# A decoder layer on one core: the maxima over context and expert rows moved into the first batch's attention tiles

## The chip, the cores and the metric

One core of a Trainium2 chip. The time is the device time of one execution in microseconds (us). Each time of the kernel before is the median of the runs shown beside it.

## The reference

Four batches (B = 4) of 1024 tokens of width 1024 go through three residual steps:

```python
x = x + attn(layernorm(x))                 # causal, 16 heads of 64, 2 key/value heads
x = x + fp8(layernorm(x)) @ fp8(ctx)       # fp8: x * 448 / max|x|, rounded to fp8, scaled back
x = x + ffn(layernorm(x))                  # 16 experts choose 256 tokens each, one shared expert matrix
```

The maximum in `fp8` is one over the whole tensor: no value of `ctx` (4 x 1024 x 1024) can be rounded before the last one has been looked at. The kernel also scales the expert matrix (1024 x 1024) by a power of two that comes from its maximum.

## The kernel before, in words

Tokens are handled in tiles of 128 rows, `NT` = 32 of them, `QT` = 8 a batch. Context has 32 such tiles of rows, the expert matrix `DT` = 8. The program has a **setup**, an **attention** phase over the 32 tiles, a phase for context and router, and a last one for the experts; the change lies in the first two.

**Setup.** Weights are transposed and split into a high and a low fp16 half. Then k, v and, in eight blocks, q of the first half batch are projected: each q block is 24 matmuls on TensorE (L889, L723 to L725), evacuated to `qt` and copied as the high half by ScalarE (L1033, L1039), and its low half is split off by VectorE (`split_q`, L1397). Two PSUM banks alternate; `qt` is single, so a block is evacuated only when the one before is split (L1030). The first scores wait until the last block is split.

**Attention.** Each tile takes its 16 heads in eight pairs. The first four tiles of a batch (short, `NARROW` = 4) handle two heads in one unit; the last four (long) one head a unit, two units a pair. A unit goes through scores (TensorE, L752 to L755), row maximum and bias (VectorE, L1430, L1432), exponentials (ScalarE, L1062), transposes of the probabilities (TensorE, L783 or L787), their high half (ScalarE, L1071 or L1076) and low half (VectorE, L1441 or L1447), and the product with v (L795 to L797). Scores run two units ahead. Between the steps of a unit TensorE is given pieces of other matmuls (`fill`): the next half batch's q, k, v and the output product of the tile before. Each engine's queue is in the order in which the program lists it. At the end of a pair VectorE and ScalarE each work through a list named `extras(p)`, written out by hand by pair number: layer norm of a later tile of x (L1353 to L1378), residuals (L1466), low halves of the output (`o_low`, L1458), statistics of the finished rows (L1472 to L1493), and the two things that the change moves.

**The maxima** (`tile_max`, L1505): a load of 128 rows into one of two buffers `cx` (`load_mag`, L506, on SP's queue), then one reduction of 128 x 1024 on VectorE (recorded at L1270). Load n waits until maximum n - 2 is done. There are 40 (32 context, 8 expert). Before, 24 stand in the setup, three behind each split of a q block (L1601 to L1604), and four in each of the tiles 0 to 3, in pairs 2, 3, 5 and 6 (L1552).

**The scales** (`context_scales`, L1606) come once all 40 are done: two small reductions, a maximum over partitions on POOL (L1861), seven small instructions. Before, they stand at the end of tile 3, and ScalarE waits for them at tile 4 (L1173).

**The rounding of a context tile** (`contexts`, by tile): load into `cx`, scaling on ScalarE in pair 1 (`scale_ctx`, L1103), a bit operation on VectorE in pair 2 (`ctx_magic`, L1510), three passes on POOL (L1846, L1848, L1854), and a store. A second one of the same tile comes in pairs 5 and 6. Before, each tile from 4 to 31 rounds one, and tiles 7, 14, 15 and 23 two.

**SP's queue** in a tile: the second half of the previous output is transposed by DMA (`transpose_o`), then loads for the maxima, the load of x1, the transposes of normalised x, a load of x (L578 to L582), the first half of this tile's output (L583), the store of x1 (L585).

At the end of a batch, in pair 7 of its last tile, the next batch's k is split by VectorE (`split_k`, L1387) before TensorE can make that batch's first scores.

Of the kernel before, what the change touches and what calls it, by code (L numbers as in the profile page):

```python
# [40 lines left out]
NT = B * L // P  # L41
QT = L // P
# [27 lines left out]
def decoder_layer(nc, x, ctx_w, mask, wq, bq, wk, bk, wv, bv, wo, router_w, router_b, expert_w, expert_b, out):  # L70
# [9 lines left out]
    with ExitStack() as ctx:  # L80
# [361 lines left out]
        LAST = B * UNITS - 1  # L442
        doubles = (QT - 1, 2 * QT - 2, 2 * QT - 1, 3 * QT - 1)
        contexts = {}
        for t in range(NARROW, NT):
            n = sum(map(len, contexts.values()))
            contexts[t] = [n, n + 1] if t in doubles else [n]
        MAGS = 24
        final_order = [5, 6, 0, 7, 8, 1, 9, 10, 2, 11, 12, 3, 13, 14, 4] + list(range(15, NT))
# [13 lines left out]
        def _(sp):  # L463
# [84 lines left out]
            load_xa(0)  # L548
            for n in range(MAGS):
                load_mag(n)  # L550

            for t in range(NT):
                b, i = divmod(t, QT)
                if t:
                    transpose_o(t - 1, 1)
                if t < NARROW:
                    per = (NT + DT - MAGS) // NARROW
                    for n in range(MAGS + t * per, MAGS + (t + 1) * per):
                        load_mag(n)
                own = contexts[t] if t >= NARROW else []  # L560
                if b == B - 1 and i == NARROW:
# [22 lines left out]
                if t:  # L584
                    store_x1(t - 1)  # L585
                if t == NARROW - 1:
                    sp.wait_ge(mag_used, NT + DT + 2)
                    load_ctx(0)
# [409 lines left out]
        def _(act):  # L998
# [121 lines left out]
            def attention(t):  # L1120
# [3 lines left out]
                def extras(p):  # L1124
                    if p == 5 and b < B - 1:
                        x_high(t)
                    if t >= NARROW:
                        for k, n in enumerate(contexts[t]):
                            if p == 1 + 4 * k:
                                scale_ctx(n)  # L1130
                    if b == B - 1 and i >= NARROW and p in we_at(i):
                        we_high(2 * (i - NARROW) + we_at(i).index(p))
                    group_end(t * PAIRS + p)
# [38 lines left out]
            for t in range(NT):  # L1172
                if t == NARROW:  # L1173
                    act.wait_ge(ctx_scale, 1)
                attention(t)
# [65 lines left out]
        def _(dve):  # L1241
# [278 lines left out]
            def attention(t):  # L1520
# [4 lines left out]
                def extras(p):  # L1525
# [20 lines left out]
                    if p == 5:  # L1546
                        o_low(t, 0)
                    if t >= NARROW:
                        for k, n in enumerate(contexts[t]):
                            if p == 2 + 4 * k:  # L1550
                                ctx_magic(n)
                    elif p in (2, 3, 5, 6):  # L1552
                        per = (NT + DT - MAGS) // NARROW
                        tile_max(MAGS + t * per + (2, 3, 5, 6).index(p))
                    if b == B - 1 and i >= NARROW and p in we_at(i):
# [45 lines left out]
            for et in range(PAIRS):  # L1601
                split_q(0, 0, et)
                for k in range(3):
                    tile_max(3 * et + k)  # L1604

# [16 lines left out]
            for t in range(NT):  # L1622
                attention(t)
                if t == NARROW - 1:
                    context_scales()
# [182 lines left out]
        def _(pool):  # L1808
# [47 lines left out]
            for t in range(NT):  # L1856
                if t < (B - 1) * QT:
                    inverse_root(t)
                if t == NARROW - 1:
                    pool.wait_ge(amc_ready, 1)  # L1860
                    G.partition_all_reduce(am3r[:], am3[:], P, bass.bass_isa.ReduceOp.max).then_inc(amcr_ready, 1)  # L1861
                if t >= NARROW:
                    for n in contexts[t]:
                        context(n)

# [40 lines left out]
```

## Time and profile before

| what | value |
|---|---|
| median of 3 runs | 2263.49 us (2262.53 to 2264.55) |
| the profiled execution | 2269.93 us |
| its span, first to last instruction | 2268.1 us |
| busy in the span | TensorE 2081.6, VectorE 1853.0, ScalarE 1322.1, POOL 425.0 us |
| first row maximum of attention | 152.12 us |

All times of rows are microseconds from the span's start. PE is TensorE, PEld its weight loads, DVE VectorE, ACT ScalarE, POOL GpSimd, SP SyncE (SPq its queue of DMA issues). A busy TensorE is not TensorE at its peak, as matmuls are pipelined and their ends modelled. In square brackets stands how long the engine was idle before a row and which instruction, by engine, name and line, ended that. PEclk is the granted TensorE clock, 1.00 for 2.4 GHz. From the timeline, tile t of attention begins at: 0 at 152.1, 1 at 186.9, 2 at 230.1, 3 at 268.2, 4 at 312.0, 5 at 360.9, 6 at 414.8, 7 at 472.9, 8 at 551.1 us.

### The profile page before, as it was taken

Reading aid. Unit: us, or ns where it says so; the run is one execution under the profiler, and the core shown is the slowest. Engines: PE = TensorE matmul, PEld = TensorE weight load, DVE = VectorE, ACT = ScalarE, POOL = GpSimd, SP = SyncE. Lnnn points to the kernel's source line nnn. Section 1 sums busy time; section 2 is a strip of 40 time slices with the busy share of each in tenths; the row PEclk is TensorE's granted clock in tenths of the full one; section 3 lists DMA queues with packets and bytes.
Section 4 is the critical chain, followed back from the end, with each engine's and each line's share of the span. In section 5 each row is a group of like instructions: output and inputs, shape, how many; then the busy total and the mean of one; then the engine's idle time right before and its main releaser. Section 6 shows DMA issues by size and latency. Waiting matters only on the chain.

```text
span 2268.1 us, 45698 instructions
## 1 busy us (share of the span) xinstructions
PE 2081.6 (92%) x18372; PEld 1280.0 (56%) x18402; DVE 1853.0 (82%) x3571; ACT 1322.1 (58%) x2866; POOL 425.0 (19%) x313
## 2 busy tenths in 40 slices
PE   4958999998999999889999998999995899999997
PEld 3525656666466666646566664666673454555543
DVE  7757898887788888778888876779997999994469
ACT  5336667776567777666777765577883444442111
POOL 0000012112312222232122131211210000002059
PEclk8979999999999999999999999999998999999999
DMA  7243432223242223224222221124214457431087
GB/s 280 75 148 102 114 94 62 62 62 75 69 110 66 62 62 76 71 66 106 77 62 62 62 62 47 54 69 159 62 53 156 142 176 205 149 104 50 1 283 273
DMA packets 212805, 230.67 MB, mean 102 GB/s; under 512 B 162032, under 2 KB 162160, under 8 KB 212592
## 3 DMA queue, kind: packets, MB, share of 16 engines
q1 hardware_dynamic: 212592, 227.73, 34.7%
q8 instruction: 145, 2.38, 0.4%
q14 instruction: 68, 0.56, 0.1%
HBM read 130.17 MB, written 59.77 MB: 84 GB/s over the span
## 4 chain that ended last, share of the span: by engine, by line
PE 34%; DVE 25%; ACT 7%; issue 5%; DMA 2%; POOL 0%; SPq 0%; DVEq 0%; ACTq 0%
DVE pT L1447 4%; DVE negmax L1430 4%; PE ps L787 3%; PE ps L952 3%; PE ps L953 2%; PE ps L954 2%; PE ps L916 2%; PE ps L723 2%; PE ps L725 2%; PE ps L724 2%; DVE x2l L1803 2%; ACT prob L1062 2%; PE ps L752 2%; PE ps L755 2%; PE ps L820 2%
## 5 line engine op out<-in xcount | busy, mean ns | idle before, releaser
L1062 ACT ACTIVATE prob<-ps,ebias,sc 128x512 f32<-128x512 f32 (+7 forms) x512 | 424.1, 833 | 139.7 <-DVE ebias L1432 137.8
L1430 DVE TENSOR_REDUCE negmax<-ps 128x1 f32<-128x768 f32 (+7 forms) x384 | 363.1, 946 | 89.1 <-PE ps L755 88.1
L1447 DVE TENSOR_TENSOR pT<-ps,pT 128x384 f16<-128x384 f32 (+2 forms) x640 | 350.4, 589 | 64.5 <-ACT pT L1076 62.9
L1076 ACT ACTIVATE pT<-ps 128x384 f16<-128x384 f32 (+2 forms) x640 | 300.1, 524 | 79.7 <-PE ps L787 77.0
L752 PE MATMUL ps<-k_sb,q_sb 128*128 128x512 f16 (+3 forms) x768 | 252.1, 330 | 42.7 <-DVE q_sb L1397 17.7
L787 PE MATMUL ps<-id_f,prob 128*128 128x128 f32 x1664 | 235.7, 278 | 21.9 <-DVE pT L1447 20.1
L755 PE MATMUL ps<-k_sb,q_sb 128*128 128x512 f16 (+3 forms) x768 | 248.4, 329 | 0.0
L795 PE MATMUL ps<-v_sb,pT 128*128 128x64 f16 x2304 | 242.8, 194 | 5.5 <-ACT o_sb L1084 4.5
L797 PE MATMUL ps<-v_sb,pT 128*128 128x64 f16 x2304 | 242.9, 194 | 0.0
L796 PE MATMUL ps<-v_sb,pT 128*128 128x64 f16 x2304 | 242.8, 194 | 0.0
L795 PEld LDWEIGHTS ps<-v_sb,pT 128*128 128x128 f16 x2304 | 209.6, 98 | 50.6 <-ACT o_sb L1084 8.1
L723 PE MATMUL ps<-xT,wT 128*128 128x512 f16 x576 | 223.5, 388 | 8.4 <-ACT qt L1033 4.3
L796 PEld LDWEIGHTS ps<-v_sb,pT 128*128 128x128 f16 x2304 | 205.8, 98 | 41.2 <-issue 0.3
L1084 ACT ACTIVATE o_sb<-ps,rinv 128x64 f32<-128x64 f32 x512 | 132.3, 312 | 165.8 <-PE ps L797 149.7
L724 PE MATMUL ps<-xT,wT 128*128 128x512 f16 x576 | 223.0, 387 | 0.0
L725 PE MATMUL ps<-xT,wT 128*128 128x512 f16 x576 | 222.4, 386 | 0.0
L787 PEld LDWEIGHTS ps<-id_f,prob 128*128 128x128 f32 x1664 | 184.5, 141 | 54.1 <-DVE pT L1447 39.9
L797 PEld LDWEIGHTS ps<-v_sb,pT 128*128 128x128 f16 x2304 | 206.0, 98 | 0.0
L820 PE MATMUL ps<-woT,oT 128*128 128x512 f16 x512 | 197.6, 386 | 4.0 <-DMA oT<-o_hl 2.5
L821 PE MATMUL ps<-woT,oT 128*128 128x512 f16 x512 | 197.7, 386 | 0.0
L822 PE MATMUL ps<-woT,oT 128*128 128x512 f16 x512 | 197.1, 385 | 0.0
L952 PE MATMUL ps<-w_e,x3T 128*128 128x512 f16 x512 | 194.8, 380 | 0.0
(234 smaller groups left out, 4258.3 us busy)
## 6 DMA issues: line engine op xcount, KB each, us to landing
cx<-in_ctx_dram SPq DMA_DIRECT2D x64, 512.0 KB, 4.2
x<-in_x_dram SPq DMA_DIRECT2D x32, 512.0 KB, 3.6
x_dram<-x SPq DMA_DIRECT2D x32, 512.0 KB, 3.2
x1l<-x_dram SPq DMA_DIRECT2D x32, 512.0 KB, 3.3
x_dram<-x1l SPq DMA_DIRECT2D x29, 512.0 KB, 2.6
x2l<-x_dram SPq DMA_DIRECT2D x28, 512.0 KB, 5.2
out_dram<-x2l SPq DMA_DIRECT2D x28, 512.0 KB, 3.8
xa<-in_x_dram SPq DMA_DIRECT2D x24, 512.0 KB, 4.4
```

The source lines that it names most:

```text
L723: mm(bank, wT[:, 0, d, cols], xT[:, 0, d, toks], start=(d == 0), stop=False)
L724: mm(bank, wT[:, 0, d, cols], xT[:, 1, d, toks], start=False, stop=False)
L752: mm(bank, q, k_sb[:, j, 0, c:c + n], start=True, stop=False)
L755: last = mm(bank, q, k_sb[:, j, 1, c:c + n], start=False, stop=True)
L787: last = nc.tensor.transpose(psT[:, blocks.start + n, :], prob[:, g % 2, k * P:(k + 1) * P], id_f[:])
L795: mm(o, own(0, t), v_sb[:, t, 0, vc], start=(t == 0), stop=False)
L796: mm(o, own(0, t), v_sb[:, t, 1, vc], start=False, stop=False)
L797: last = mm(o, own(1, t), v_sb[:, t, 0, vc], start=False, stop=(t == i))
L1062: A(prob[:, slot, 512 * j:512 * j + width], src, ACT.Exp, scale=col(CEXP), bias=ebias[:, slot, j:j + 1], accum_out=rsum[:, h:h + 1]).then_ ...
L1076: A(pT[:, slot, 0, keys, :], psT[:, blocks, :], ACT.Copy).then_inc(pT_hi, 1)
L1430: V.tensor_reduce(negmax[:, slot, 0:heads], src, AX_X, ALU.max, negate=True).then_inc(max_ready, heads)
L1447: V.tensor_tensor(pT[:, slot, 1, keys, :], psT[:, blocks, :], pT[:, slot, 0, keys, :], ALU.subtract)\
```

## The change

No maximum stays in the setup, and only two loads are issued ahead. All 40 stand in tiles 0 to 7: six, six, four, four, four, four, five and seven, in the pairs that `mags_at` lists. The load for a maximum is issued after the one two before it, in two places of SP's work on a tile: those behind a maximum of pairs 0 to 4 ahead of the load of x1, those of pairs 5 to 7 at the tile's end. The scales move from the end of tile 3 to that of tile 7, with ScalarE's wait and POOL's reduction. Rounding begins at tile 8; tiles 12 to 15 and 20 to 23 round two.

```diff
--- before.py
+++ after.py
@@ -440,12 +440,18 @@
             return (4, 6) if i == NARROW else (2, 5)
 
         LAST = B * UNITS - 1
-        doubles = (QT - 1, 2 * QT - 2, 2 * QT - 1, 3 * QT - 1)
+        doubles = tuple(b * QT + i for b in (1, 2) for i in range(NARROW, QT))
         contexts = {}
-        for t in range(NARROW, NT):
+        for t in range(QT, NT):
             n = sum(map(len, contexts.values()))
             contexts[t] = [n, n + 1] if t in doubles else [n]
-        MAGS = 24
+        mags_at = [(1, 2, 3, 5, 6, 7), (1, 2, 3, 5, 6, 7), (2, 3, 5, 6), (2, 3, 5, 6),
+                   (2, 3, 5, 6), (2, 3, 5, 6), (1, 2, 3, 5, 6), (1, 2, 3, 4, 5, 6, 7)]
+        mag_n = {}
+        for t in range(QT):
+            for p in mags_at[t]:
+                mag_n[t, p] = len(mag_n)
+        assert len(mag_n) == NT + DT
         final_order = [5, 6, 0, 7, 8, 1, 9, 10, 2, 11, 12, 3, 13, 14, 4] + list(range(15, NT))
         from_dram = [g for g in final_order if g < NT - 4]
         first, second = 0, 1
@@ -546,18 +552,21 @@
             sp.wait_ge(x0T_done, QT)
             load_x1(0)
             load_xa(0)
-            for n in range(MAGS):
+            for n in range(2):
                 load_mag(n)
+
+            def load_mags(t, pairs):
+
+                for p in pairs:
+                    if (t, p) in mag_n and mag_n[t, p] + 2 < NT + DT:
+                        load_mag(mag_n[t, p] + 2)
 
             for t in range(NT):
                 b, i = divmod(t, QT)
                 if t:
                     transpose_o(t - 1, 1)
-                if t < NARROW:
-                    per = (NT + DT - MAGS) // NARROW
-                    for n in range(MAGS + t * per, MAGS + (t + 1) * per):
-                        load_mag(n)
-                own = contexts[t] if t >= NARROW else []
+                load_mags(t, range(5))
+                own = contexts.get(t, [])
                 if b == B - 1 and i == NARROW:
 
                     sp.wait_ge(qk_done, len(qk_n))
@@ -583,7 +592,8 @@
                 transpose_o(t, 0)
                 if t:
                     store_x1(t - 1)
-                if t == NARROW - 1:
+                load_mags(t, range(5, PAIRS))
+                if t == QT - 1:
                     sp.wait_ge(mag_used, NT + DT + 2)
                     load_ctx(0)
                 if own:
@@ -1124,10 +1134,9 @@
                 def extras(p):
                     if p == 5 and b < B - 1:
                         x_high(t)
-                    if t >= NARROW:
-                        for k, n in enumerate(contexts[t]):
-                            if p == 1 + 4 * k:
-                                scale_ctx(n)
+                    for k, n in enumerate(contexts.get(t, [])):
+                        if p == 1 + 4 * k:
+                            scale_ctx(n)
                     if b == B - 1 and i >= NARROW and p in we_at(i):
                         we_high(2 * (i - NARROW) + we_at(i).index(p))
                     group_end(t * PAIRS + p)
@@ -1170,7 +1179,7 @@
                 evacuate_qk(S_BANK + 1 - et % 2, ("q", 0, 0, et))
             exponentials(0)
             for t in range(NT):
-                if t == NARROW:
+                if t == QT:
                     act.wait_ge(ctx_scale, 1)
                 attention(t)
             evacuate_o(NT * PAIRS - 1)
@@ -1545,13 +1554,11 @@
                         o_low(t - 1, 1)
                     if p == 5:
                         o_low(t, 0)
-                    if t >= NARROW:
-                        for k, n in enumerate(contexts[t]):
-                            if p == 2 + 4 * k:
-                                ctx_magic(n)
-                    elif p in (2, 3, 5, 6):
-                        per = (NT + DT - MAGS) // NARROW
-                        tile_max(MAGS + t * per + (2, 3, 5, 6).index(p))
+                    for k, n in enumerate(contexts.get(t, [])):
+                        if p == 2 + 4 * k:
+                            ctx_magic(n)
+                    if (t, p) in mag_n:
+                        tile_max(mag_n[t, p])
                     if b == B - 1 and i >= NARROW and p in we_at(i):
                         we_low(2 * (i - NARROW) + we_at(i).index(p))
                     if t >= 2:
@@ -1600,8 +1607,6 @@
                 w_low(10 + r)
             for et in range(PAIRS):
                 split_q(0, 0, et)
-                for k in range(3):
-                    tile_max(3 * et + k)
 
             def context_scales():
                 dve.wait_ge(mag_used, NT + DT + 2)
@@ -1621,7 +1626,7 @@
             row_max(1)
             for t in range(NT):
                 attention(t)
-                if t == NARROW - 1:
+                if t == QT - 1:
                     context_scales()
             row_sums(NT * PAIRS - 1)
             x1_halves(NT - 2, 0)
@@ -1856,12 +1861,11 @@
             for t in range(NT):
                 if t < (B - 1) * QT:
                     inverse_root(t)
-                if t == NARROW - 1:
+                if t == QT - 1:
                     pool.wait_ge(amc_ready, 1)
                     G.partition_all_reduce(am3r[:], am3[:], P, bass.bass_isa.ReduceOp.max).then_inc(amcr_ready, 1)
-                if t >= NARROW:
-                    for n in contexts[t]:
-                        context(n)
+                for n in contexts.get(t, []):
+                    context(n)
 
             pool.wait_ge(am3_ready, 1)
             G.partition_all_reduce(am3r[:], am3[:], P, bass.bass_isa.ReduceOp.max).then_inc(am3r_ready, 1)
```

## Rows read from the trace of the kernel before

**Rows 1.** Timeline, VectorE: start us, length us, engine, line, operation, [idle before <-releaser]

```profile
89.21 1.38 DVE L1397 TENSOR_TENSOR q_sb<-qt,q_sb 64x512 f16<-64x512 f32 x2 [0.68 <-ACT q_sb L1039]
...
143.95 1.39 DVE L1397 TENSOR_TENSOR q_sb<-qt,q_sb 64x512 f16<-64x512 f32 x2
...
150.99 1.22 DVE L1270 TENSOR_REDUCE amc<-cx 128x1 f32<-128x1024 f32 x1 [1.66 <-DMA cx<-in_ctx_dram]
...
152.12 0.41 DVE L1430 TENSOR_REDUCE negmax<-ps 128x2 f32<-128x256 f32 x1
...
193.49 0.69 DVE L1441 TENSOR_TENSOR pT<-ps,pT 128x512 f16<-128x512 f32 x1 [3.76 <-ACT pT L1071]
...
230.59 0.96 DVE L1430 TENSOR_REDUCE negmax<-ps 128x2 f32<-128x768 f32 x1 [0.36 <-PE ps L755]
...
310.10 0.18 DVE L1608 TENSOR_REDUCE am<-amc 128x1 f32<-128x32 f32 x1
...
311.98 0.17 DVE L1453 RECIPROCAL rinv<-rsum 128x2 f32<-128x2 f32 x1
```

**Rows 2.** View by line or tile: ns min/median/max; idle us of its engine, times

```profile
L1270 DVE TENSOR_REDUCE amc<-cx x40: 1208/1219/1221, 90.6 to 306.7; 128x1 f32<-128x1024 f32 x40
...
  DMA cx<-in_ctx_dram: 24.5, 18
...
L1512 DVE TENSOR_SCALAR cx<-cx x32: 681/684/695, 331.5 to 1681.6; 128x1024 int32<-128x1024 int32 x32
...
L1387 DVE TENSOR_TENSOR k_sb<-qt,k_sb x32: 672/687/2734, 70.1 to 1407.1; 64x512 f16<-64x512 f32 x32
```

**Rows 3.** Timeline, TensorE, end of the setup

```profile
90.64 0.38 PE L724 MATMUL ps<-xT,wT 128*128 128x512 f16 x1
...
92.80 0.38 PE L725 MATMUL ps<-xT,wT 128*128 128x512 f16 x1
...
145.48 0.26 PE L752 MATMUL ps<-k_sb,q_sb 128*128 128x128 f16 x1 [17.65 <-DVE q_sb L1397]
```

**Rows 4.** Timeline, ScalarE, first two q blocks

```profile
87.11 0.77 ACT L1033 ACTIVATE qt<-ps,bqk,sc 128x512 f32<-128x512 f32 x1
...
91.28 0.78 ACT L1033 ACTIVATE qt<-ps,bqk,sc 128x512 f32<-128x512 f32 x1 [2.10 <-PE ps L725]
```

**Rows 5.** Windows, tiles 5, 7: stretch, length, PE PEld DVE ACT POOL busy (x), PEclk, DMA

```profile
360.90:414.80 53.90, 53.19 (x564) 35.28 (x561) 47.14 (x104) 40.54 (x91) 10.75 (x10) 1.00 0.30 72
...
472.90:551.10 78.20, 72.35 (x818) 51.10 (x814) 62.13 (x113) 54.18 (x105) 19.40 (x13) 0.96 0.22 55
```

**Rows 6.** Timeline, TensorE, probability transposes of tile 5

```profile
386.35 1.01 PE L787 MATMUL ps<-id_f,prob 128*128 128x128 f32 x6 [0.61 <-DVE pT L1447]
...
392.90 0.82 PE L787 MATMUL ps<-id_f,prob 128*128 128x128 f32 x6
...
396.08 0.82 PE L787 MATMUL ps<-id_f,prob 128*128 128x128 f32 x6
```

**Rows 7.** Windows, in and after the setup (columns as in rows 5)

```profile
87.00:115.00 28.00, 24.96 (x116) 11.11 (x114) 18.53 (x20) 9.03 (x15) 0.00 (x0) 1.00 0.52 162
...
132.00:159.00 27.00, 6.48 (x30) 3.70 (x31) 15.42 (x22) 6.55 (x17) 0.00 (x0) 0.50 0.56 175
```

**Rows 8.** SP's queue in tile 1, and issue to landing of the loads of L510

```profile
229.17 0.58 SPq L528 DMA_DIRECT2D x_dram<-x  x1
...
DMA to landing us min/median/max: 3.4/4.0/7.3
```

**Rows 9.** Timeline, VectorE and TensorE, last pair of tile 7

```profile
540.11 5.30 DVE L1387 TENSOR_TENSOR k_sb<-qt,k_sb 64x512 f16<-64x512 f32 x4
...
545.47 0.29 PE L752 MATMUL ps<-k_sb,q_sb 128*128 128x128 f16 x1 [4.57 <-DVE k_sb L1387]
```

**Rows 10.** Windows, tiles 14 and 22 (columns as in rows 5)

```profile
818.30:876.40 58.10, 57.31 (x632) 38.71 (x629) 52.05 (x106) 44.83 (x92) 17.12 (x13) 1.00 0.27 61
...
1221.40:1279.40 58.00, 57.20 (x628) 38.60 (x625) 51.34 (x104) 43.81 (x91) 10.77 (x10) 1.00 0.26 60
```

## The prediction

> **What bounds the kernel now.** I read the stages in the order in which the change meets them: first VectorE's timeline in the stretch where the first batch's q is projected, then ScalarE's and TensorE's in the same stretch, then busy time by window over the attention tiles, last the timelines at the two places where a wait is moved.
>
> In the setup VectorE is the bound, and it is itself waiting for data. The last maximum starts at 150.99 after 1.66 us without work, ended by the load of its context tile, and only then, at 152.12, comes the first row maximum of attention [rows 1]. The 40 maxima take 1.219 us each, and VectorE stood idle 24.5 us before 18 of them until a load landed [rows 2]. TensorE is not the bound here: it idled 17.65 us before the first scores, until the last q was split, at 145.48 [rows 3]. From 90.64 to 92.80 the starts of the projection matmuls are ten steps apart [rows 3], so 0.216 us each, and a block of 24 needs 5.18 us. A block is freed quickly: ScalarE starts to evacuate the first at 87.11 [rows 4], VectorE ends its split at 89.21 + 1.38 = 90.59 [rows 1], 3.48 us later.
>
> In the attention tiles both TensorE and VectorE are nearly full. Tile 5 (long, sixth of the batch) is 53.9 us long, with 53.19 busy on TensorE and 47.14 on VectorE; tile 7 is 78.2 with 72.35 and 62.13 [rows 5]. TensorE sets the pace where nothing is late: from 392.90 to 396.08 a unit takes 3.18 us, 16 units 50.9. The other 3 us of tile 5 are waits such as the 0.61 at 386.35, where VectorE's low half of the probabilities was late [rows 6]. So a maximum is not simply free there; it depends on the pair in which it stands.
>
> **The setup.** The change removes 24 maxima (and the loads that fed them, but for the first two) from between the splits. What is late next is TensorE. ScalarE takes the second block at 91.28 after a wait for TensorE [rows 4]; six more blocks at 5.18 end at 122.4; evacuation and split take 3.48, to 125.8; I allow 0.9 for the first scores, an estimate from the 0.14 us between split and scores (143.95 + 1.39 = 145.34 to 145.48) [rows 1, 3] and six short matmuls at the low clock. The first row maximum then starts at 126.7, not at 152.12: **-25.4** (25 to 26).
>
> The granted clock averaged 0.50 (1.2 GHz) in 132 to 159, after the setup's pauses of TensorE, and 1.00 (2.4 GHz) in 87 to 115 [rows 7]. Now TensorE works without a pause to 122 and idles less before the tiles. At most the 7 us from 152 to 159 would run in half the time, 3.5 less; no gain is the other end. The pause before the first scores stays, so I take a value near no gain: **-1.0**.
>
> **Tiles 0 to 3.** Tiles 2 and 3 keep four maxima in the same pairs. Tiles 0 and 1 get two more each, in pairs 1 and 7. Those in pair 1 I cost at nothing: VectorE waits there for TensorE and ScalarE; with that cover gone they cost 1.2 each. Those in pair 7 have a new wait. Their load may be issued only after the maximum of pair 5, and it stands on SP's queue behind the transposes of x and o and, in tile 1, a store that began at 229.17 and took 0.58; a load lands 4.0 us after its issue in the median [rows 8], so at 233.8. The maximum ends at 235.0, and VectorE's next row maximum, now at 230.59 [rows 1], is 4.4 late, as VectorE's queue is in order. Behind it wait ScalarE's exponentials and TensorE's transposes. TensorE holds scores one unit ahead, which hides about half: **+2.2**, between 0 and 4.4. In tile 0 the same lateness falls into a longer idle time, 3.76 us before 193.49 [rows 1]: **+1.3**, same bounds. SP's other waits cost nothing: behind them stand the loads of x1 and the transposes of x, which need pairs 4 and 5 of the same tile anyway.
>
> The scales of context leave the end of tile 3 (310.10 to 311.98 on VectorE [rows 1]): 1.9 at most, nothing at least; tile 4 then runs at TensorE's pace: **-0.5**.
>
> **Tiles 4 to 7.** They get 4, 4, 5 and 7 maxima and lose 1, 1, 1 and 2 roundings. A rounding is 0.684 us of VectorE [rows 2], besides ScalarE and POOL. VectorE's net is 20 x 1.219 - 5 x 0.684 = 21.0 us. All hidden is 0, all on the path 21.0. Idle VectorE time (6.8 us in tile 5, 16.1 in tile 7 [rows 5]) would hold them, but pairs 3 and 5 already carry a residual, a split or a normalisation between one pair's probabilities and the next pair's row maximum, while pairs 2 and 6 give the time back later. I take one maximum in three as telling, at about 1 us each: **+7.0**.
>
> **End of the first batch.** The k split takes 5.30 us for its four instructions at 540.11, and TensorE idles 4.57 us for it until 545.47 [rows 9]; the median instruction of that line takes 0.687, the longest 2.734 [rows 2]. Here POOL was rounding. No rounding is left in tile 7, so 5.30 - 4 x 0.687 = 2.55 go off the path: **-2.5**, between 0 and that. Against it come the last maximum and the scales after it, 1.2 + 1.9, and ScalarE now waits for them before an exponential that it did early. VectorE had idle time here. Between 0 and 3.1: **+1.3**. POOL's reduction of the maxima waits in tile 7 instead of 3; behind it stands the root of tile 8, whose seed comes in pair 2 anyway: 0.
>
> **Batches two and three.** Five roundings move into tiles 12, 13, 20, 21, 22. Tile 14 (two roundings) takes 58.1 us, tile 22 (one) 58.0, though VectorE has 52.05 against 51.34 busy and ScalarE 44.83 against 43.81 [rows 10]: **0**. TensorE is the cover; without it each costs 0.7 + 1.0. From tile 24 on nothing changes.
>
> **Sum:** -25.4 - 1.0 + 2.2 + 1.3 - 0.5 + 7.0 - 2.5 + 1.3 = **-17.6 us**. The profiled execution took 2269.93 us, its span 2268.1, so 1.8 lie around it; it is 6.4 above the median of the runs, 2263.49. I carry the difference over: 2252.3 profiled, **2245.9** as a median.
>
> **A rule against the change.** The rows show VectorE's k split held from a median of 0.687 to 2.734 us while POOL rounds [rows 2, 9], and tile 14's second rounding costing nothing [rows 10]. The Trainium skill, "SBUF — State Buffer", section "SBUF: two separate sides", says that VectorE, with two inputs in SBUF, and GpSimd hold a shared port pair as an exclusive lock for a whole instruction. The held split agrees with that; by the rule alone the five moved roundings could each block one, and the third rival below prices it.
>
> **The rivals.**
> - *All maxima hidden.* For it: idle VectorE time in each long tile [rows 5]. Against it: waits of TensorE for VectorE without them [rows 6]. Then the +7.0, +2.2, +1.3 and +1.3 fall away: -29.4, 2234.1.
> - *VectorE becomes the bound of the long tiles.* All 21.0 instead of 7.0: -3.6, 2259.9. Against it: 6.8 to 16 us of idle time a tile.
> - *Moved roundings hold VectorE.* Five instructions held by 2.734 - 0.687 = 2.05 each: +10.2, so -7.4, 2256.1. Against it: [rows 10].
> - *Slower: the projection falls to 1.2 GHz.* Place: the six q blocks. At half the clock a block takes 10.36 instead of 5.18 us, the six 31.1 more: +13.5, 2277.0. It decides from the fourth slow block on (17.6 / 5.18 = 3.4). Against it: 1.00 granted in 87 to 115 although TensorE had pauses that now go [rows 7].
>
> **How the numbers follow.** Forecast 0.62 (2240 to 2251), all hidden 0.15, VectorE as bound 0.13, held by roundings 0.06, slow projection 0.04. The range 2235 to 2257 holds the forecast, the held case and about half of the first two rivals, whose mild forms lie between: 0.82. Below 0.2% (4.5 us) a measurement here can't tell a change from none. Faster: 0.62 + 0.15 + 0.06 and 0.08 of VectorE as bound, 0.91; same: the other 0.05; slower 0.04.
>
> **What would show it.** Right: q blocks 5.2 us apart, first row maximum near 127, the k split at the end of tile 7 below 3 us, idle VectorE before the maxima of pair 7 in tiles 0 and 1, tiles 4 to 7 longer by some 7 us in sum, tiles 12, 13 and 20 to 22 unchanged. Wrong: blocks still near 8 us, the low clock in the projection, or tiles 4 to 7 longer by 20 us.

## The result and the profile after

| what | before | after |
|---|---|---|
| median of six runs each, us | 2263.59 (2261.47 to 2265.74) | 2253.10 (2249.32 to 2254.57) |
| ratio, 95% interval | | 0.9952 (0.9939 to 0.9965) |
| the profiled execution, us | 2269.93, a second one 2265.04 | 2253.53 |

The change makes the kernel 10.5 us faster, by between 0.35% and 0.61%; the forecast was 17.6. The time lies in the range given, 4 us inside its upper end, but above the 2240 to 2251 that stood for the forecast itself. Lines have moved by 5 to 10: L1270 is now L1279, L1397 L1406, L1387 L1396, L1430 L1439, and the load of L510 that of L516.

**Setup.** ScalarE, first and last q block of eight; TensorE's first scores; VectorE's last split and first row maximum:

```profile
91.47 0.78 ACT L1043 ACTIVATE qt<-ps,bqk,sc 128x512 f32<-128x512 f32 x1 [2.10 <-PE ps L735]
...
122.55 0.78 ACT L1043 ACTIVATE qt<-ps,bqk,sc 128x512 f32<-128x512 f32 x1 [3.10 <-PE ps L735]
```

```profile
126.19 0.27 PE L762 MATMUL ps<-k_sb,q_sb 128*128 128x128 f16 x1 [3.68 <-DVE q_sb L1406]
```

```profile
124.66 1.39 DVE L1406 TENSOR_TENSOR q_sb<-qt,q_sb 64x512 f16<-64x512 f32 x2 [3.79 <-ACT q_sb L1049]
127.10 0.42 DVE L1439 TENSOR_REDUCE negmax<-ps 128x2 f32<-128x256 f32 x1 [1.06 <-PE ps L765]
```

Between the second block and the eighth lie six steps of (122.55 - 91.47) / 6 = 5.18 us, and each now ends a wait for TensorE. TensorE's 17.65 us of idle time before the first scores [rows 3] are 3.68. Attention begins at 127.10, not at 152.12 [rows 1].

**A late load.** SP's queue in tile 1, then VectorE in its last pair:

```profile
196.79 3.78 SPq L502 DMA_TRANSPOSE xT<-xhl  x2
200.61 0.58 SPq L489 DMA_DIRECT2D xa<-in_x_dram  x1
201.29 2.50 SPq L510 DMA_TRANSPOSE oT<-o_hl  x2
203.84 0.58 SPq L534 DMA_DIRECT2D x_dram<-x  x1
204.46 7.02 SPq L516 DMA_DIRECT2D cx<-in_ctx_dram  x3
```

```profile
209.90 1.22 DVE L1279 TENSOR_REDUCE amc<-cx 128x1 f32<-128x1024 f32 x1 [5.38 <-DMA cx<-in_ctx_dram]
...
211.11 0.94 DVE L1439 TENSOR_REDUCE negmax<-ps 128x2 f32<-128x768 f32 x1
```

The load for the maximum of pair 7 is issued at 204.46, behind two transposes, a load and a store. VectorE stands still for 5.38 us, and the next row maximum, which the other engines wait for, comes at 211.11. By line, the maxima and the k split:

```profile
L1279 DVE TENSOR_REDUCE amc<-cx x40: 1202/1210/1221, 136.1 to 537.3; 128x1 f32<-128x1024 f32 x40
...
  DMA cx<-in_ctx_dram: 10.5, 2
```

```profile
L1396 DVE TENSOR_TENSOR k_sb<-qt,k_sb x32: 673/687/2734, 70.3 to 1393.7; 64x512 f16<-64x512 f32 x32
```

Where 18 maxima waited 24.5 us in all [rows 2], two now wait 10.5: the late loads of pair 7 in tiles 0 and 1.

**Long tiles.** Windows of tiles 5, 7 and 14 (columns as in rows 5), then VectorE and TensorE in tile 5 around the maximum of pair 2:

```profile
342.90:398.90 56.00, 53.74 (x567) 35.29 (x564) 51.03 (x108) 39.63 (x90) 2.04 (x7) 1.00 0.37 100
...
459.40:540.50 81.10, 76.13 (x841) 53.05 (x837) 67.45 (x127) 51.05 (x100) 2.43 (x8) 0.98 0.26 68
...
805.00:863.10 58.10, 57.30 (x620) 38.63 (x619) 52.04 (x105) 44.67 (x91) 19.66 (x14) 1.00 0.34 74
```

```profile
364.81 1.21 DVE L1279 TENSOR_REDUCE amc<-cx 128x1 f32<-128x1024 f32 x1
365.94 0.50 DVE L1495 TENSOR_REDUCE ext<-x 128x1 f32<-128x342 f32 x1
366.35 0.50 DVE L1496 TENSOR_REDUCE ext<-x 128x1 f32<-128x342 f32 x1
366.77 0.15 DVE L1462 RECIPROCAL rinv<-rsum 128x2 f32<-128x2 f32 x1
366.84 0.94 DVE L1439 TENSOR_REDUCE negmax<-ps 128x1 f32<-128x768 f32 x1
367.81 0.21 DVE L1441 TENSOR_SCALAR ebias<-negmax,sc 128x1 f32<-128x1 f32 x1
367.94 1.01 DVE L1456 TENSOR_TENSOR pT<-ps,pT 128x384 f16<-128x384 f32 x2
```

```profile
368.54 0.33 PE L797 MATMUL ps<-id_f,prob 128*128 128x128 f32 x1 [1.13 <-DVE pT L1456]
```

From 364.81 to the probabilities' low half VectorE has not one pause, so the maximum's 1.21 us come out at the other end as 1.13 us in which TensorE waits. Tile 5 is 2.1 us longer than in [rows 5], tile 7 2.9 (1.7 against the second profile of before); tile 14, which rounds two as before, is unchanged [rows 10].

**End of the first batch.** VectorE, then TensorE:

```profile
528.65 2.78 DVE L1396 TENSOR_TENSOR k_sb<-qt,k_sb 64x512 f16<-64x512 f32 x4
...
537.35 1.21 DVE L1279 TENSOR_REDUCE amc<-cx 128x1 f32<-128x1024 f32 x1
...
540.56 0.42 DVE L1439 TENSOR_REDUCE negmax<-ps 128x2 f32<-128x256 f32 x1
```

```profile
531.49 0.23 PE L762 MATMUL ps<-k_sb,q_sb 128*128 128x128 f16 x1 [2.04 <-DVE k_sb L1396]
```

The k split takes 2.78 us, not 5.30, and TensorE waits 2.04 for it, not 4.57 [rows 9]. The last maximum and the scales, from 537.35 to 540.4, stand ahead of a row maximum.

**Where the time went, by stage.** Lengths in us, worked out from VectorE's timeline; a tile begins where the row sums of the last pair before it are inverted (tile 0 with its first row maximum). "Again" is the second profile of before.

| stage | before | again | after | again to after | forecast |
|---|---|---|---|---|---|
| to the first row maximum | 152.1 | 153.5 | 127.1 | -26.4 | -25.4 |
| tiles 0, 1 | 78.0 | 77.1 | 83.9 | +6.8 | -1.0 + 1.3 + 2.2 |
| tiles 2, 3 | 81.9 | 82.5 | 79.0 | -3.5 | with the next |
| tiles 4 to 7 | 239.1 | 240.3 | 250.4 | +10.1 | with the next |
| tile 8 | 37.1 | 35.5 | 35.0 | -0.5 | -0.5 + 7.0 - 2.5 + 1.3 |
| tiles 9 to 31 | 1126.2 | 1125.3 | 1125.4 | +0.1 | 0 |
| after attention | 553.8 | 549.1 | 550.9 | +1.8 | 0 |
| span | 2268.1 | 2263.2 | 2251.7 | -11.5 | -17.6 |

### The profile page after: what moved, and what is told of

It is laid out like the page before. It is cut to its first block, busy times and chain, and to the rows that moved or that the text cites. A ratio compares the mean times of both kernels' runs of the same rounds, so it can differ in the third digit from the quotient of the medians.

```text
span 2251.7 us, 45699 instructions
## 1 busy us (share of the span) xinstructions
PE 2079.3 (92%) x18372; PEld 1279.6 (57%) x18402; DVE 1846.5 (82%) x3571; ACT 1323.1 (59%) x2866; POOL 423.7 (19%) x313
## 4 chain that ended last, share of the span: by engine, by line
PE 34%; DVE 25%; ACT 8%; issue 5%; DMA 2%; POOL 0%; SPq 0%; DVEq 0%; ACTq 0%
DVE pT L1456 4%; DVE negmax L1439 4%; PE ps L797 3%; PE ps L962 3%; PE ps L963 2%; PE ps L964 2%; PE ps L926 2%; PE ps L733 2%; PE ps L735 2%; DVE x2l L1808 2%; PE ps L734 2%; ACT prob L1072 2%; PE ps L762 2%; PE ps L765 2%; PE ps L830 2%
## 5 line engine op out<-in xcount | busy, mean ns | idle before, releaser
L1439 DVE TENSOR_REDUCE negmax<-ps 128x1 f32<-128x768 f32 (+7 forms) x384 | 363.2, 946 | 74.6 <-PE ps L765 73.6
L1851 POOL TENSOR_SCALAR cx<-cx 128x1024 f32<-128x1024 f32 x32 | 119.1, 3722 | 401.9 <-DVE cx L1521 400.6
```

The lines of the kernel that those rows point to most:

```text
L1439: V.tensor_reduce(negmax[:, slot, 0:heads], src, AX_X, ALU.max, negate=True).then_inc(max_ready, heads)
```

## The experiments

The theory: the setup gave what was forecast, and two things took back more than half of it: late loads at two places, and maxima in those pairs of the long tiles in which VectorE goes from one unit to the next without a pause. Edits are shown in part; `...` stands for lines left out, of code as of a profile.

**1. The load ahead.**

```diff
-                load_mags(t, range(5))
+                load_mags(t, range(6))
...
-                load_mags(t, range(5, PAIRS))
+                load_mags(t, range(6, PAIRS))
```

> The changed kernel with one edit: the load that follows the maximum of pair 5 (for pair 7, or for the next tile) is issued ahead of the tile's transposes and store on SP's queue instead of behind them. Theory (the load of tile 1's pair 7 is late because of its place on SP's queue, and costs 5.7 us, twice the 2.2 of the prediction): tile 1 gets 4 to 6 us shorter, VectorE's idle time of 5.38 us before that maximum falls below 1.5, and the median falls from 2253.1 to 2247 to 2249. Rival (the wait is hidden later, or the maximum itself in pair 7 is what costs): within 1.5 us of 2253.1.

Measured: median 2246.92, ratio to before 0.9920 (0.9906 to 0.9935). SP's queue and VectorE at the same place of tile 1:

```profile
196.11 0.33 SPq L516 DMA_DIRECT2D cx<-in_ctx_dram  x1
196.54 3.33 SPq L502 DMA_TRANSPOSE xT<-xhl  x2
```

```profile
202.03 1.21 DVE L1279 TENSOR_REDUCE amc<-cx 128x1 f32<-128x1024 f32 x1
203.23 0.94 DVE L1439 TENSOR_REDUCE negmax<-ps 128x2 f32<-128x768 f32 x1
```

The load now goes ahead of the transposes and the maximum waits for nothing. Tiles 0 and 1 together fall from 83.9 to 77.1 us: 6.8 (tile 0 by 5.7, tile 1 by 1.1). Pair 7 of tile 1 goes from 9.65 to 4.18; pair 7 of tile 0 from 7.70 to 2.44, of which the next pair, from 5.06 to 9.41, takes 4.35 back; that next pair is the first of tile 1. The theory holds for the sum and the place. The late load of tile 0 cost only 0.9 net, as the prediction said of the longer idle time behind it, that of tile 1 5.5.

**2. No maxima in the long tiles.** The 20 of tiles 4 to 7 and their loads are left out; the scales then come from 20 tiles of rows and a constant.

```diff
-                   (2, 3, 5, 6), (2, 3, 5, 6), (1, 2, 3, 5, 6), (1, 2, 3, 4, 5, 6, 7)]
+                   (), (), (), ()]
...
-                sp.wait_ge(mag_used, NT + DT + 2)
+                sp.wait_ge(mag_used, MAXIMA + 2)
```

> The changed kernel with the 20 maxima of tiles 4 to 7 and their loads left out (the two scales then come from 20 tiles of rows and a constant 1.0); the scales stay at the end of tile 7. Theory (those maxima cost 8 to 9 us in sum, above all those in pairs 1, 3 and 5, and the others are hidden): tiles 4 to 7 are 8 to 9 us shorter than in the changed kernel, median 2244 to 2246. Rival 1 (all maxima hidden, something else lengthened these tiles): 2252 to 2254. Rival 2 (VectorE is the bound there, each maximum costs its 1.22 us): 24 us shorter, 2229.

Measured: median 2236.17, ratio 0.9877 (0.9859 to 0.9895). Tiles 4 to 7 take 235.6 us instead of 250.4, 14.8 less, and tile 5 has no gap on TensorE left (window, columns as in rows 5):

```profile
338.30:391.30 53.00, 52.98 (x565) 35.29 (x562) 46.57 (x104) 39.65 (x90) 2.03 (x7) 1.00 0.23 55
```

The size was wrong, between the theory and the second rival: the maxima cost 14.8 of their 20 x 1.21 = 24.2 us. What hid it is in the same tile: with neither maxima nor a rounding, tile 5 is 53.0 us, 0.95 shorter than before the change. So the one rounding that the change took out of it had not been free, and the 8 to 9 us of the theory were a net of the two. Experiment 8 tests that.

**3. The setup alone, on the kernel before.** The 24 maxima of the setup and their loads are left out; the scales come from 16 tiles of rows and a constant.

```diff
-        MAGS = 24
+        MAGS = 0
+        MAXIMA = 16
...
-                for k in range(3):
-                    tile_max(3 * et + k)
```

> The kernel before with the 24 maxima of the setup and their loads left out, all else as before: 16 maxima in tiles 0 to 3, the scales at the end of tile 3, rounding from tile 4 on (the two scales come from 16 tiles of rows and a constant 1.0). Theory (the whole gain is the setup's, 25.0 us to the first row maximum and 0.9 in tile 0): median 2263.6 - 26 = 2237 to 2239, first row maximum at 127. Rival (part of what the setup gains is given back later whatever the maxima do, as in a lower clock or a later wait for a load): first row maximum at 127, but the median 2243 or more.

Measured: median 2237.86, ratio 0.9882 (0.9868 to 0.9896), against 2264.83 for before on the same chip: -27.0. The first row maximum starts at 126.35, and no later tile gives anything back. The theory holds: 27 us is what there was to gain.

**4. Before, again.** No edit.

> The kernel before, unchanged, for a second profile. The two profiled executions differ by 16.4 us where the medians differ by 10.5. Theory (the profiled execution of before was a slow one, by 2.9 us in the stages after attention and by some in tiles 9 to 31): span 2259 to 2264, the stages after attention 551 us as in the changed kernel, tiles 0 to 7 within 0.5 us of the first profile. Rival (the change shortens the later stages as well): 553.8 us again.

Measured: 2265.04 us, span 2263.2, 549.1 us after attention. The theory holds for the stages after attention, 4.7 us of the first profile's excess; tiles 0 and 7 differ by 0.9 and 1.1, a little more than it said. So about three quarters of the 6.4 us that the prediction carried over as "above the median" lay in stages that the change does not touch.

**5. Early rounding at the batch ends.** The two batch ends that still round in pair 6:

```diff
-                        if p == 2 + 4 * k:
+                        if p == 2 + (3 if i == QT - 1 else 4) * k:
                             ctx_magic(n)
```

(and ScalarE's scaling from pair 5 to 4 in the same way)

> The changed kernel with one edit: in the tiles 15 and 23 (the last of a batch) the second rounding starts one pair earlier (scaling in pair 4, bit operation in pair 5), so that POOL is done before VectorE splits the next batch's k in pair 7. Theory (the split is held while POOL rounds; this is the 2.5 us a batch end of the prediction's term, seen at the two batch ends where a rounding is left): the slowest of the split's instructions falls from 2.7 to 0.7 us, the tiles 15 and 23 get 2.5 to 3.5 us shorter each, the median falls by 5 to 7 us below the changed kernel's 2253.1. Rival (the split waits for something else there, or the time is given back in tiles 16 and 24): within 1.5 us of 2253.1.

Measured: median 2246.89, ratio 0.9909 (0.9891 to 0.9927). Last pair of tile 15 in the changed kernel: POOL, VectorE, TensorE.

```profile
931.66 2.67 POOL L1859 TENSOR_TENSOR cq<-cx 128x1024 bf16<-128x1024 f32 x1
```

```profile
930.97 5.31 DVE L1396 TENSOR_TENSOR k_sb<-qt,k_sb 64x512 f16<-64x512 f32 x4
```

```profile
936.33 0.29 PE L762 MATMUL ps<-k_sb,q_sb 128*128 128x128 f16 x1 [4.57 <-DVE k_sb L1396]
```

And with the early rounding, with all k splits by line at the end:

```profile
922.39 2.36 POOL L1859 TENSOR_TENSOR cq<-cx 128x1024 bf16<-128x1024 f32 x1
```

```profile
929.77 2.77 DVE L1396 TENSOR_TENSOR k_sb<-qt,k_sb 64x512 f16<-64x512 f32 x4
```

```profile
932.61 0.29 PE L762 MATMUL ps<-k_sb,q_sb 128*128 128x128 f16 x1 [2.04 <-DVE k_sb L1396]
```

```profile
L1396 DVE TENSOR_TENSOR k_sb<-qt,k_sb x32: 673/686/690, 69.0 to 1387.6; 64x512 f16<-64x512 f32 x32
```

POOL has ended (924.75) five microseconds ahead of the split, no instruction of the split takes over 0.69 us, and TensorE's wait is 2.5 shorter, as forecast for tile 7. Tiles 15 and 23 are 3.7 us shorter each. By pairs, tile 15 gains 1.6 in pairs 5 and 6, where the bit operation moves, and 2.1 in pair 7, where the granted clock is also higher, 0.89 against 0.81. In run 9, with the same edit, pair 7 of tile 15 stays at 0.80 and the tile gains 2.2. So part of the 3.7 goes with the clock. Here 1.7 came back in tile 16, whose granted clock was 0.83 in pair 4; in run 9 tile 16 is as before. The Trainium skill, "SBUF — State Buffer", section "SBUF: two separate sides", describes such a hold as a lock on a port pair that VectorE with two SBUF inputs and GpSimd share. The split has two SBUF inputs, and the runs agree as far as this place goes (the last section has a limit of it).

**6. The same maxima in other pairs.** The edit stands on that of experiment 1:

```diff
+        mags_at = [(1, 2, 3, 5, 6, 7)] * 4 + [(0, 4, 6, 7)] * 4
```

> The changed kernel with the same 40 maxima in other pairs: 1, 2, 3, 5, 6, 7 in each of the tiles 0 to 3, and 0, 4, 6, 7 in each of the tiles 4 to 7; loads issued ahead of the transposes as in the run with the load ahead. Theory (a maximum costs nothing in a pair in which VectorE itself waits, 0, 6 and 7 of a long tile, and its full 1.1 us in pairs 1, 2, 3): tiles 4 to 7 are 9 to 12 us shorter than in the changed kernel, the short tiles 0 to 4.5 us longer than with the load ahead, the median 13 to 17 us below 2253.1. Rival (the number of maxima counts, not their place): only the 6 us of the loads, 2246 to 2248.

Measured: median 2242.17, ratio 0.9897 (0.9884 to 0.9910), 10.9 us below the changed kernel. Place matters, but the theory's rule was wrong: tiles 4 to 7 are 244.1, only 6.3 shorter, not 9 to 12, and tiles 2 and 3, with two more maxima each, are 3.0 longer than in run 1.

**7. Eight back in the setup.** As 6, with one maximum behind each split of the setup and `(0, 6)` in the long tiles.

> As the run with other pairs, but with eight of the maxima back in the setup, one behind each split of a q block, and only pairs 0 and 6 of the long tiles used. Theory (a q block leaves VectorE more than 3 us idle, so one maximum there is hidden, and only three a block made it the bound; pairs 0 and 6 of a long tile are free): first row maximum at 126 to 128, tiles 4 to 7 13 to 15 us shorter than in the changed kernel, median 16 to 21 us below 2253.1. Rival (the loads land too slowly beside the setup's others, so one a block holds it back too): first row maximum at 133 or later, the median 2240 or more.

Measured: median 2238.23, ratio 0.9880 (0.9867 to 0.9893). The setup's half of the theory holds (first row maximum at 127.3), the long tiles' half does not: 241.6 in sum, 8.9 less instead of 13 to 15, and the median is 14.9 below the changed kernel's instead of 16 to 21. The lengths of the pairs of tile 5, in us, worked out from the starts of the inversions of the row sums, say why:

```
pair                      0      1      2      3      4      5      6      7    sum
no maximum             9.17   5.99   7.57   5.81   6.59   6.94   4.15   6.79   53.0
changed (2,3,5,6)      9.17   6.00   8.71   6.93   6.57   7.66   5.27   5.66   56.0
run 6   (0,4,6,7)      9.18   5.99   7.57   5.81   7.71   6.54   5.28   6.78   54.9
run 7   (0,6)         10.30   5.99   7.57   5.81   6.59   6.95   5.27   5.66   54.1
run 9   (6,7)          8.05   5.99   7.57   5.81   6.59   6.94   5.28   6.79   53.0
before, rounding in 2  9.17   5.99   8.52   5.82   6.57   6.94   4.15   6.79   53.9
run 8, rounding in 6   9.18   5.99   7.57   5.81   6.59   6.94   4.75   6.19   53.0
```

A maximum lengthens its own pair by 1.13 in nearly every place (by 0.7 in pair 5). What differs is whether the next pair gives it back: pair 7 gives back what stands in 6 (5.66 against 6.79), pair 0 what stood in 7 of the tile before; pair 5 gives back 0.4 of what stands in 4; pairs 1, 3 and 4 give nothing to what stands in 0, 2 and 3. That holds for tile 5. In tile 7 pair 1 gives back what stands in 0 (9.45 in runs 6, 7 and 9, against 10.58), and pair 3 what stands in 2 (8.11 in run 9, against 9.23). VectorE's 2.3 us of idle time in pair 0 of tile 5 lie ahead of the place where its extra work stands, so they help pair 7, not pair 0.

**8. A rounding later, on the kernel before.** Tiles 4 to 6 round in pairs 5 and 6 instead of 1 and 2.

```diff
-                            if p == 2 + 4 * k:
+                            if p == (6 if t < QT - 1 else 2) + 4 * k:
                                 ctx_magic(n)
```

> The kernel before with the roundings of tiles 4 to 6 moved from pairs 1 and 2 to pairs 5 and 6, nothing else. Theory (a rounding in pair 2 costs a long tile 0.95 us, one in pair 6 nothing, which is why the five that move into tiles with one already there cost nothing): tiles 4, 5 and 6 each 0.9 to 1.0 us shorter, tiles 12 to 14 as before. Rival (the first rounding of a tile is free as well, and tile 5 was shorter without it for another reason): no tile changes by over 0.2 us.

Measured: one time, 2263.91; tiles 4, 5 and 6 are 1.3, 1.0 and 1.0 us shorter than in the second profile of before, tiles 12 to 14 unchanged. The theory holds: in the table, 0.60 in pair 6 is given back in pair 7, 0.95 in pair 2 is not. This is also why the roundings that the change moved into tiles 12, 13 and 20 to 22, in pair 6, cost nothing.

**9. By the new rule.** Loads ahead, early rounding, and 12 maxima in the setup:

```diff
+        mags_at = [(1, 2, 3, 5, 6, 7)] * 2 + [(2, 3, 5, 6)] * 2 + [(6, 7)] * 3 + [(0, 2)]
+        SETUP = (2, 2, 2, 2, 2, 1, 1, 0)
...
                 split_q(0, 0, et)
+                for k in range(SETUP[et]):
+                    tile_max(sum(SETUP[:et]) + k)
```

> All 40 maxima, put by the prices that the runs so far gave: 12 in the setup (two behind each of the first five q splits, one behind the next two), pairs 1, 2, 3, 5, 6, 7 of tiles 0 and 1, pairs 2, 3, 5, 6 of tiles 2 and 3, pairs 6 and 7 of tiles 4 to 6, pairs 0 and 2 of tile 7; loads ahead of the transposes; the second rounding of tiles 15 and 23 early. Theory (a maximum is free where VectorE's next wait comes behind it, in the following pair, so that its time is given back there): tiles 4 to 7 together 235.6 to 238 us, as without any maximum there (235.6; the changed kernel has 250.4), first row maximum at 126 to 128, median 24 to 29 us below the changed kernel's 2253.1. Rival (pairs 6 and 7 can't both give their time back, and two maxima a block hold the setup back as three did): tiles 4 to 7 at 240 or more, first row maximum at 131 or later, median above 2233.

Measured: median 2225.74, ratio 0.9824 (0.9811 to 0.9838); 27.4 below the changed kernel. Tiles 4 to 7 take 235.7 us with eight maxima, in sum as without any (235.6), and the first row maximum stands at 126.6. Tiles 5 and 6 are as without to 0.01 us. Tile 4 is 1.1 longer, as no maximum stands in the last pair ahead of it that its first could give back; tile 7 is 1.1 shorter, as its pairs 0, 1 and 3 give back three maxima and it has two. VectorE in the setup and in tile 5:

```profile
108.61 1.39 DVE L1406 TENSOR_TENSOR q_sb<-qt,q_sb 64x512 f16<-64x512 f32 x2 [0.16 <-ACT q_sb L1049]
110.03 1.22 DVE L1279 TENSOR_REDUCE amc<-cx 128x1 f32<-128x1024 f32 x1
112.45 1.22 DVE L1279 TENSOR_REDUCE amc<-cx 128x1 f32<-128x1024 f32 x1 [1.20 <-DMA cx<-in_ctx_dram]
113.79 1.39 DVE L1406 TENSOR_TENSOR q_sb<-qt,q_sb 64x512 f16<-64x512 f32 x2
...
378.50 1.21 DVE L1279 TENSOR_REDUCE amc<-cx 128x1 f32<-128x1024 f32 x1
...
383.10 1.09 DVE L1439 TENSOR_REDUCE negmax<-ps 128x1 f32<-128x896 f32 x1 [1.02 <-PE ps L765]
385.28 1.21 DVE L1279 TENSOR_REDUCE amc<-cx 128x1 f32<-128x1024 f32 x1
...
388.86 1.16 DVE L1456 TENSOR_TENSOR pT<-ps,pT 128x512 f16<-128x512 f32 x2 [1.06 <-ACT pT L1086]
```

Two maxima fit between two splits, 113.79 - 108.61 = 5.18 us apart, with one wait for a load among them. After either maximum of tile 5 VectorE still finds 1 us in which it waits for another engine. The rival falls, in the setup as in the tiles.

**10. Roundings moved too.** In short tiles from pair 2 to 6, in tiles 12 to 14 and 20 to 22 from 2 and 6 to 4 and 7:

```diff
+        def magic_at(t, k):
+            i = t % QT
+            if i == QT - 1 or t >= 3 * QT:
+                return (2, 5)[k]
+            return 6 if i < NARROW else (4, 7)[k]
```

> As the run with free places, but with the roundings of batches two and three moved too: in short tiles the bit operation from pair 2 to 6; in tiles 12 to 14 and 20 to 22 from pairs 2 and 6 to 4 and 7; tiles 15 and 23 as in that run. Theory (a rounding in pair 2 costs a long tile 0.95 us, one in pair 7 nothing, one in pair 4 about 0.3): tiles 12 to 14 and 20 to 22 each 0.4 to 0.9 us shorter than in the run with free places, 3 to 5 us in all. Rival (the store of the first rounding now stands on SP's queue ahead of the load of x1 and the transposes of x, which then come late): these tiles 1 us longer or more.

Measured: median 2247.09, ratio 0.9912 (0.9899 to 0.9926), 21 us worse than 9. Tiles 12 to 14 are 19.2 us longer, 20 to 22 17.6. First pair of tile 13, POOL and VectorE:

```profile
728.96 2.35 POOL L1862 TENSOR_TENSOR cx<-cx 128x1024 f32<-128x1024 f32 x1
731.39 2.67 POOL L1868 TENSOR_TENSOR cq<-cx 128x1024 bf16<-128x1024 f32 x1
```

```profile
729.04 5.56 DVE L1413 TENSOR_TENSOR q_sb<-qt,q_sb 64x512 f16<-64x512 f32 x2
```

The rival's size came true, but mostly by another mechanism. A q split of 1.39 us takes 5.56 while POOL makes the two-input passes of the rounding from pair 7. Of the 128 instructions of q splits 16 take over 1 us, against 4 in run 9; the twelve new ones stand at the beginnings of tiles 13 to 15 and 21 to 23. It is not the splits alone. In pair 5 of tile 12, which has no held split, the output's low half takes 2.84 us instead of its median of 0.68, beside the same two passes:

```profile
710.33 2.84 DVE L1474 TENSOR_TENSOR o_hl<-o_sb,o_hl 128x512 f16<-128x512 f32 x1
```

Take all of VectorE's instructions that last over 0.2 us, and over a fifth, longer than the median of their kind. Each of them overlaps a pass of POOL, and their time above the medians is 15.6 us in tiles 12 to 14, against 0.3 in run 9. ScalarE's waits for a rounding's load, the rival's mark, are 0.80 and 0.74 us in tiles 12 and 13. So the hold is the larger part of the 19.2, though some of it is given back: in tile 15, with 3.9 us held in its first pair, that pair is 3.3 longer than in run 9 and the next 2.1 shorter. The short tiles 8 to 11 got 9.8 us shorter.

**11. Short tiles alone.** As 9, with the short tiles' rounding in pair 6:

```diff
+            return 6 if i < NARROW else (2, 5 if i == QT - 1 else 6)[k]
```

> As the run with free places, with the bit operation of the one rounding of each short tile from 8 on moved from pair 2 to pair 6 (its scaling from 1 to 5); the long tiles keep pairs 2 and 6, the tiles 15 and 23 pairs 2 and 5. Theory (the last run's loss came from the long tiles alone, whose second rounding waited for its load; the short tiles gained 2.1 to 2.5 us each): twelve short tiles each 2 us shorter or more, the long tiles 12 to 14 and 20 to 22 as in the run with free places, median 2198 to 2206. Rival (the short tiles' gain hung on the long tiles' places, or is given back in the long tiles whose first rounding is now loaded late): above 2218.

Measured: median 2188.63, ratio 0.9658 (0.9640 to 0.9675): the fastest version, 64 us below the changed kernel and 9 below what the theory gave. No split is held any more; in run 10 the slowest had taken 2.812:

```profile
L1411 DVE TENSOR_TENSOR q_sb<-qt,q_sb x128: 684/686/689, 88.3 to 1456.3; 64x512 f16<-64x512 f32 x128
```

The theory was right that the short tiles' gain stands by itself; the cause that it gave for the last run's loss, the wait for the load, is the smaller part in that run's trace. The profiled execution took 2194.35 us, the longest of five; the tiles below are of it. Tiles 24 and 25, in which the changed kernel's remaining held q splits stand, gain 12.0 us together against run 9; the splits are 7.6 us shorter there, and pair 5 of both ran at a granted clock of 1.00 instead of 0.82 and 0.89. The other ten short tiles gain from 0.6 (tile 26) to 3.9 (tile 8), where the theory gave each 2 or more. They had held instructions too: by the count of experiment 10, over all tiles, that time is 43.1 us before, 40.6 in the changed kernel, 35.4 in run 9, 58.2 in run 10 and 13.4 here. That is 22.0 less than in run 9, where the profiled execution is 30.5 shorter. How much of the gain is the hold, how much the bit operation's own place and how much the clock was not taken apart further.

## Why the prediction was right, and where it was wrong

- **The setup, -25.4.** Right: TensorE became the bound at 5.18 us a block, the first row maximum came at 127.1 for 126.7, and the stage gave 25.0 to 26.4 against two profiles of before. Run 3, with the setup's maxima left out and nothing else, gains 27.0 in medians. The granted clock was 1.00 in 87 to 122, so the slower rival fell.
- **The late loads, +1.3 and +2.2.** This step failed, and by it 4.3 of the 6 to 7 us that were missing. Its mechanism, the load behind the transposes and the store, is what run 1 shows; its size was 6.8 with the tile's other small terms instead of 2.5 (with the clock's -1.0). In tile 0 the longer idle time took 4.35 of 5.26 back: 0.9. In tile 1 all of it told: 5.5, above the upper bound of 4.4. Two terms were wrong there. The load took 5.4 us from its issue at 204.46 to the maximum at 209.90, not the median of 4.0 [rows 8]. And "TensorE holds scores one unit ahead, which hides about half" had no row behind it: beside VectorE's 5.38 us ScalarE waited 4.58 and TensorE 3.69 (to 212.90), and the pair got 5.5 longer, so nothing of it was hidden.
- **Tiles 2 to 8, +5.3** (the scales, the maxima, the batch end). Measured +6.1, but in part by two errors that cancel. "One maximum in three" was too few: run 2 puts the twenty at 14.8 us, 61% of their length. The roundings that left were taken as part of one net of VectorE's work; runs 2 and 8 show 1.0 to 1.3 us for each of tiles 4 to 6. The prediction named pairs 3 and 5 as costly and 2 and 6 as giving the time back: right for 3, 5 and 6, wrong for 2.
- **The small terms.** The clock's -1.0: in run 3, where tile 0 keeps its four maxima, it takes 33.2 us, 0.7 to 1.6 less than in the two profiles of before, so the size was right. The maxima of pair 1, at nothing: right; with the loads ahead tile 1 takes 43.1 us with six maxima, 43.2 before with four. The scales' -0.5: tile 3 is 2.2 shorter without them, but tile 4 takes nearly all of it back; tiles 3 and 4 are 91.4 in run 2 and 91.6 in run 8, which has the scales in tile 3 (a rounding stands there in pair 6 of tile 4, and none in run 2). The batch end's +1.3 was not isolated: the last pair of tile 7 and the first of tile 8 are 2.7 us shorter together than in the second profile, where the k split and this term had 1.2.
- **The k split, -2.5.** Right: 4.57 to 2.04 of TensorE's wait is 2.53, and run 5 takes the same off two more batch ends.
- **Batches two and three, 0.** Right: tiles 12 to 14 and 20 to 22 agree within 0.05 us. The rival of held roundings did not come true for the five moved ones: no split of these five tiles takes over 0.69 us, as none falls into POOL's two-input passes there. That the measured 2253.1 lies near this rival's 2256.1 is chance. Where POOL does meet VectorE it costs just that kind of time (runs 5 and 10). Tile 14 alone, on which the prediction rested the zero, does not show how much the roundings of the short tiles hold (experiment 11).
- **The base.** The prediction carried the profiled execution's 6.4 us above the median over to the result. Against that profile the changed kernel's is 16.4 shorter, which looks like the forecast; 2.9 of it lay after attention, in stages that the change leaves alone. The second profile gives 11.5, the medians 10.5.
- All maxima hidden, and VectorE as the bound, were both wrong in the long tiles: run 2 lies between them, at 61%.

## What to carry to other kernels

In these tiles, work put between two units on an engine that runs its list in order was free only where that engine's next wait came behind it, before a busy engine needed its result; an idle share of the tile, or idle time earlier in the same pair, does not tell that, a table of the lengths pair by pair does. A load that feeds such work is as early as the queue that issues it lets it be: look at what is listed ahead of it. And look for the instruction whose longest time is several times its median: here it marked where two engines met, and two edits that moved one of them gained 6.2 us (run 5) and, by that and by their place, 37 us (run 11 against 9).

## What the runs showed of the hardware

The hold of VectorE's splits by POOL depends on POOL's instruction. In the changed kernel a q split of the first tile of batch two falls into POOL's one-input pass of 3.67 us and takes its usual time, POOL first, VectorE second:

```profile
555.07 3.67 POOL L1851 TENSOR_SCALAR cx<-cx 128x1024 f32<-128x1024 f32 x1
```

```profile
555.95 1.41 DVE L1406 TENSOR_TENSOR q_sb<-qt,q_sb 64x512 f16<-64x512 f32 x2
```

Over before, after and the runs 5, 9, 10 and 11, 48 split instructions begin within such a one-input pass and take 0.68 to 0.71 us; the 42 that begin within one of the two two-input passes (2.35 us each, the second 2.67 where it meets a split) take 1.15 to 2.81. No other split of the six kernels takes over 1 us. The section of the Trainium skill named in experiment 5 lets the lock hold against any GpSimd instruction that reads SBUF; here it held the splits only against those with two inputs, and the measurement decides.

Other instructions of VectorE are held too, and some of them have one tensor as input: in the changed kernel's tiles 8 and 10, the bias and the normalisation of x.

```profile
558.89 2.31 DVE L1441 TENSOR_SCALAR ebias<-negmax,sc 128x2 f32<-128x2 f32 x1
```

```profile
643.07 2.56 DVE L1383 TENSOR_SCALAR xa<-xa,mv,root 128x1024 f32<-128x1024 f32 x1
```

Their medians are 0.23 and 0.81 us, and both stand beside a two-input pass, of 2.35 and 2.36 us. The one-input pass holds the bias of two heads as well, though less: 9 of the 43 that begin within it in the six kernels take 0.2 to 0.5 us longer. Row maxima and the low halves of the probabilities that begin within any of the passes are at most 0.07 us longer.
